# Routing stretch of a state-space mixer with top-1 experts: centred router weights, one-hot rows on three engines, opening fetch from the list, filler matmuls

## What was changed

- The mean over the 256 columns is taken off the router weights in the kernel: `router_mean` by a matmul with ones, `router_c` on GpSimd. So the logits need no term with the tokens' mean: VectorE's two steps with it and two of GpSimd's go, and one column group of the small weight product.
- The small weight product moves from step 9 to step 12 of `block_a`, and a matmul of ones (`router_sums`) comes at step 7.
- The low one-hot rows: before, rows 0 to 23 on VectorE and 24 to 31 on GpSimd. After, 0 to 15 on VectorE, 16 to 27 on ScalarE as relu(1 - |lo - lane|) in three groups of four, and 28 to 31 on GpSimd. VectorE still makes all of `slot_r`.
- The opening fetch takes its indices from the list `ids` itself, without the copy to `id_in`.
- TensorE gets filler matmuls on a bank that nothing reads: 8 after the mixer, 3 at each of several steps of the routing, and 16 in place of 12 behind the list.

```diff
+                if k == 1:
+                    pool.wait_ge(s_rm, 1)
+                    pool.tensor_tensor(router_c[:], w_mix_s[:, :, 0:NE],
+                                       router_mean[:].unsqueeze(1).to_broadcast([P, KC, NE]),
+                                       ALU.subtract).then_inc(s_rcw, 1)
...
-            pool.tensor_tensor(by_block(router_term[:]), all_e(neg_mean[:]), all_rows(sums_r[:, 0, :]),
-                               ALU.mult).then_inc(s_rp, 1)
             pool.tensor_tensor(ROUTER, ROUTER, all_e(std[:]), ALU.mult).then_inc(s_rp, 1)
-            pool.wait_ge(s_rp, 2)
-            pool.tensor_tensor(ROUTER, ROUTER, by_block(router_term[:]), ALU.subtract).then_inc(s_rp, 1)
-            pool.wait_ge(s_rp, 3)
-            pool.tensor_tensor(ROUTER, ROUTER, all_rows(sums_r[:, 1, :]), ALU.add).then_inc(s_rp, 1)
+            pool.wait_ge(s_rp, 1)
+            pool.tensor_tensor(ROUTER, ROUTER, all_rows(sums_r[:]), ALU.add).then_inc(s_rp, 1)
...
-            for r in range(HOT[-1].start, NR):
+            for r in range(HOT_G.start, HOT_G.stop):
                 last = pool.tensor_scalar(lo_hot[:, r, :], lane[:], lo_f[:, r:r + 1], None, ALU.is_equal)
...
-            fetch(0)
+            for h in range(2):
+                pool.indirect_dma_start(fetched[:, h, :], None, scratch[:, :],
+                                        bass.IndirectOffsetOnAxis(ap=ids[:, h:h + 1], axis=0)).then_inc(s_in, 16)
+            pool.sem_inc(s_idc, 1)
...
+            act.wait_ge(s_yc, 1)
+            act.activation(router_mean[:], YROUTE[:, 0:NE], ACT.Copy, scale=1.0 / D).then_inc(s_rm, 1)
...
+            act.wait_ge(s_pos, 1)
+            for n, r0 in enumerate(range(HOT_S.start, HOT_S.stop, 4)):
+                far = far_v[:, r0 - HOT_S.start:r0 - HOT_S.start + 4, :]
+                for r in range(4):
+                    last = act.activation(far[:, r, :], lane[:], ACT.Abs, bias=lo_f[:, r0 + r:r0 + r + 1], scale=-1.0)
+                last.then_inc(s_hota, 1)
+                act.wait_ge(s_hota, n + 1)
+                act.activation(lo_hot[:, r0:r0 + 4, :].rearrange("p r c -> p (r c)"), far.rearrange("p r c -> p (r c)"),
+                               ACT.Relu, bias=1.0, scale=-1.0).then_inc(s_hots, 1)
...
+            def router_sums():
+                for k in range(KC):
+                    last = pe.matmul(YROUTE[:, 0:NE], ones[:], w_mix_s[:, k, 0:NE], start=(k == 0), stop=(k == KC - 1))
+                last.then_inc(s_yc, 1)
...
-                if i == 9:
+                if i == 7:
+                    router_sums()
+                if i == 12:
                     output_weights()
...
+            def idle(count):
+                for _ in range(count):
+                    one(bank[5][:, 0:P], ones[:], ones[:])
+
+            idle(8)
+            for n in range(2, R_COUNT - 1, 2):
+                pe.wait_ge(s_rt, n)
+                idle(3)
             pe.wait_ge(s_const, 13)
             pe.wait_ge(s_rt, R_COUNT)
...
+            for n in range(2, 10, 2):
+                pe.wait_ge(s_rt, R_COUNT + n)
+                idle(3)
...
-            for _ in range(12):
-                one(bank[5][:, 0:P], ones[:], ones[:])
+            idle(16)
...
-            link(dve.tensor_tensor(by_block(prob[:]), all_e(NEG_MEAN2), all_rows(sums_r[:, 0, :]), ALU.mult))
-            link(dve.tensor_tensor(by_block(pick[:]), ROUTER, by_block(prob[:]), ALU.add))
-            link(dve.tensor_tensor(by_block(logits), by_block(pick[:]), all_e(RSTD2), ALU.mult))
+            link(dve.tensor_tensor(by_block(logits), ROUTER, all_e(RSTD2), ALU.mult))
...
-                if n < len(HOT) - 1:
+                if n < HOT_V:
```

More of the change, by code:

```diff
@@ L93, in ssm_moe_kernel @@
         prefer = sb("prefer", [P, NE])
-        sums_r = sb("sums_r", [P, 2, NE])
+        sums_r = sb("sums_r", [P, NE])
+        router_mean = sb("router_mean", [P, NE])
+        router_c = sb("router_c", [P, KC, NE])
         tiles_i = sb("tiles_i", [P, NE], I32)
@@ L114, in ssm_moe_kernel @@
         xe = gate_cols[:, 14 * TT:16 * TT].rearrange("p (h d) -> p h d", h=2)
+        far_v = gate_cols[:, 16 * TT:16 * TT + 12 * P].rearrange("p (r c) -> p r c", c=P)
         slot_v = gate_cols[:, 0:NR * NSLOT].rearrange("p (r s) -> p r s", r=NR)
@@ L148, in ssm_moe_kernel @@
         chunk_w = sb("chunk_w", [P, L, S])
-        router_term = sb("router_term", [P, NR, NE])
         stats = sb("stats", [P, L, NB, 6])
@@ L193, in ssm_moe_kernel @@
         s_ycs = sem("s_ycs")
+        s_rm = sem("s_rm")
+        s_rcw = sem("s_rcw")
         s_bm = sem("s_bm")
@@ L235, in ssm_moe_kernel @@
         s_hotp = sem("s_hotp")
+        s_hota = sem("s_hota")
+        s_hots = sem("s_hots")
         s_slot = sem("s_slot")
@@ L260, in ssm_moe_kernel @@
         HOT = [slice(0, 4), slice(4, 8), slice(8, 16), slice(16, 24), slice(24, 32)]
+        HOT_V, HOT_S, HOT_G = 3, slice(16, 28), slice(28, 32)
         block = ctx.enter_context(nc.Block())
         QI = L // 4
-        EXP_COUNT = 5
-        R_COUNT = 13
+        EXP_COUNT = 3
+        R_COUNT = 11
         ROUTER = rows[:, :, :, :].rearrange("p b i w -> p i b w")[:, :, :, D:D + NE]
-        NEG_MEAN2 = rows[:, :, :, :].rearrange("p b i w -> p i b w")[:, :, :, CM]
         RSTD2 = rows[:, :, :, :].rearrange("p b i w -> p i b w")[:, :, :, CS]
@@ L286, in ssm_moe_kernel @@
         YCAT = bank67[:, 1, 0:D]
-        YROUTE = bank67[:, 1, D:D + (KC + 2) * NE]
+        YROUTE = bank67[:, 1, D:D + (KC + 1) * NE]
         def wait_apart(engine, *waits):
@@ L579, in _ @@
             block_a(L - 4, 0, True)
-            act.wait_ge(s_yc, 1)
+            block_a(L - 3, 1, True)
+            act.wait_ge(s_yc, 2)
             act.copy(w_ext[:, :, D:D + NE], YROUTE[:, 0:KC * NE].rearrange("p (m e) -> p m e", e=NE))
-            act.copy(sums_r[:], YROUTE[:, KC * NE:(KC + 2) * NE].rearrange("p (n e) -> p n e", e=NE))
+            act.copy(sums_r[:], YROUTE[:, KC * NE:(KC + 1) * NE])
             act.copy(ycat[:], YCAT).then_inc(s_ycs, 1)
-            block_a(L - 3, 1, True)
             block_a(L - 2, 0, True)
@@ L782, in output_weights @@
                 pe.wait_ge(s_bm, 1)
-                router = [w_mix_s[:, k, 0:NE] for k in range(KC)]
+                pe.wait_ge(s_rcw, 1)
                 one(YCAT, ab_t_s[:], cd_t_s[:])
                 stationary = [[w_out_t_s[:, k, m * P:(m + 1) * P] for k in range(KC)] for m in range(KC)]
-                stationary += [[ones[:]] * KC, [b_out_m[:, k, :] for k in range(KC)]]
+                stationary += [[b_out_m[:, k, :] for k in range(KC)]]
                 for n, lhs in enumerate(stationary):
                     for k in range(KC):
-                        last = pe.matmul(YROUTE[:, n * NE:(n + 1) * NE], lhs[k], router[k],
+                        last = pe.matmul(YROUTE[:, n * NE:(n + 1) * NE], lhs[k], router_c[:, k, :],
                                          start=(k == 0), stop=(k == KC - 1))
@@ L869, in _ @@
                         pe.wait_ge(s_hot, n + 1)
-                if r == HOT[-1].start:
+                if HOT_S.start <= r < HOT_S.stop and (r - HOT_S.start) % 4 == 0:
+                    pe.wait_ge(s_hots, (r - HOT_S.start) // 4 + 1)
+                if r == HOT_G.start:
                     pe.wait_ge(s_hotp, 1)
@@ L1062, in block_b @@
                     if upto == 2:
-                        dve.wait_ge(s_rp, 4)
+                        dve.wait_ge(s_rp, 2)
                     x1 = rows[:, :, bass.ds(i - 2, 1), 0:CM].rearrange("p b o d -> p b (o d)")
```

## The computation

```python
x = x + attn(layernorm(x))        # x: (2, 2048, 256)
x = x + ffn(layernorm(x))

def attn(x):
    u = x @ W_in + b_in                       # 64 states
    gate = sigmoid(x @ W_gate + b_gate)
    h[t] = h[t-1] @ A + u[t] @ Bm             # scan over time
    y = (h @ C.T + u @ D.T) * gate
    return y @ W_out + b_out

def ffn(x):
    probs = softmax(x @ router_w.T)           # 8 experts
    mask = one_hot(argmax(probs), 8)
    h = square(relu(x @ expert_fc[e]))        # 256 -> 1024
    return (h @ expert_proj[e].T) * mask      # of the chosen expert
```

## Baseline

| what | value |
|---|---|
| median of 3 runs | 437.84 us (436.4 to 438.99) |
| profiled execution, its own time | 436.53 us |
| span of its trace | 434.9 us |
| PE busy | 384.4 us (88%) |
| DVE, ACT, POOL busy | 264.0, 211.7, 235.7 us |
| mean granted TensorE clock | 0.954 of full speed |
| ACT pass over 128x512 (L647, L651) | 595 and 632 ns each |

### Its profile

How to read it: one execution, slowest core, us unless ns; L and a number is a source line. 1 busy time by engine, 2 the same in 40 slices (tenths; PEclk the granted TensorE clock), 3 DMA queues, 4 the chain that set the end, 5 groups by cost and what they waited for, 6 DMA issues and landing times.

```text
span 434.9 us, 8824 instructions
## 1 busy us (share of the span) xinstructions
PE 384.4 (88%) x2867; PEld 352.0 (81%) x2868; DVE 264.0 (61%) x533; ACT 211.7 (49%) x409; POOL 235.7 (54%) x247
## 2 busy tenths in 40 slices
PE   4699999989998148899999999999999999999980
PEld 2388888867776038899999999999999999999970
DVE  1768554446778792465666765765666766576660
ACT  2255736425343200656545857455646854664440
POOL 3273663724344064666854687754773773676331
PEclk9999999999999755899999999999999999999995
DMA  7930000000222700134341151441441152102110
GB/s 220 363 141 2 2 2 0 2 0 2 100 100 88 270 39 25 28 120 167 122 147 37 49 186 61 137 155 37 127 138 44 41 201 66 31 25 61 33 42 20
DMA packets 13728, 37.29 MB, mean 86 GB/s; under 512 B 2572, under 2 KB 8079, under 8 KB 11664
## 3 DMA queue, kind: packets, MB, share of 16 engines
q1 hardware_dynamic: 9648, 26.90, 17.7%
q0 software_dynamic: 4064, 10.20, 8.2%
HBM read 28.53 MB, written 9.60 MB: 88 GB/s over the span
## 4 chain that ended last, share of the span: by engine, by line
PE 72%; issue 8%; DVE 6%; ACT 6%; POOL 3%; DMA 2%; DVEq 1%; SPq 0%; POOLq 0%; ACTq 0%
PE bank L694 20%; PE bank L695 18%; PE bank L696 18%; PE bank L699 5%; ACT wh L639 3%; PE bank L881 2%; DVE gate L1177 2%; PE bank L771 2%; ACT gate L647 2%; PE bank L738 2%; POOL wh L430 2%; DMA rows<-x_in_dram 1%; DVE bank L1190 1%; PE bank L809 1%; PE bank L769 1%
## 5 line engine op out<-in xcount | busy, mean ns | idle before, releaser
L694 PE MATMUL bank<-xe_h,wl 128*128 128x256 f32 x320 | 91.5, 286 | 2.7 <-DVE xe_l L1183 1.7
L694 PE MATMUL bank<-wh,hid_l 128*128 128x256 f32 x320 | 91.5, 286 | 0.0
L696 PE MATMUL bank<-xe_h,wh 128*128 128x256 f32 x320 | 90.7, 283 | 0.0
L695 PE MATMUL bank<-xe_l,wh 128*128 128x256 f32 x320 | 90.6, 283 | 0.0
L695 PE MATMUL bank<-wl,hid_h 128*128 128x256 f32 x320 | 89.8, 281 | 0.0
L696 PE MATMUL bank<-wh,hid_h 128*128 128x256 f32 x320 | 89.8, 281 | 0.0
L647 ACT ACTIVATE gate<-bank 128x512 f32<-128x512 f32 x80 | 47.6, 595 | 78.2 <-PE bank L696 77.4
L1190 DVE SCALAR_TENSOR_TENSOR bank<-bank,gate 128x512 f32<-128x512 f32 x80 | 55.9, 699 | 44.3 <-ACT gate L647 44.0
L383 POOL TENSOR_TENSOR wl<-wraw,wh 128x1024 fp32r<-128x1024 f32 x28 | 67.2, 2426 | 1.8 <-ACT wh L639 1.6
L694 PEld LDWEIGHTS bank<-xe_h,wl 128*128 128x128 f32 x320 | 61.8, 193 | 3.8 <-DVE xe_l L1183 1.9
L695 PEld LDWEIGHTS bank<-xe_l,wh 128*128 128x128 f32 x320 | 61.6, 192 | 0.0
(11 more groups left out here) (187 smaller groups left out, 717.4 us busy)
## 6 DMA issues: line engine op xcount, KB each, us to landing
wraw<-fc_dram SPq DMA_DIRECT2D x8, 1024.0 KB, 4.8
wraw<-proj_dram SPq DMA_DIRECT2D x8, 1024.0 KB, 5.0
x_rows<-rows SPq DMA_DIRECT2D x4, 1064.0 KB, 4.1
rows<-x_in_dram SPq DMA_DIRECT2D x8, 512.0 KB, 7.4
fetched<-x_rows,id_in POOLq DMA_INDIRECT x44
out_dram<-gate,id_out POOLq DMA_INDIRECT x40
place_s<-place_dram SPq DMA_DIRECT2D x1, 264.0 KB, 6.3
w_gate_s<-w_gate_dram SPq DMA_DIRECT2D x1, 256.0 KB, 6.2
```

What stands on the lines that cost most here:

```text
L694: pe.matmul(dst, lhs[1], rhs[0], start=start, stop=False)
L695: pe.matmul(dst, lhs[0], rhs[1], start=False, stop=False)
L696: return pe.matmul(dst, lhs[0], rhs[0], start=False, stop=stop)
```

## Timing with the edit

Change in run time: -0.54%.

| | kernel before | changed kernel |
|---|---|---|
| median | 437.35 us (435.81 to 439.6, 11 runs) | 434.98 us (433.16 to 437.7, 11 runs) |
| ratio to before, 95% interval | 1 | 0.9946 (0.9922 to 0.997) |
| span of the profiled execution | 434.9 us | 433.1 us |
| mean granted TensorE clock | 0.954 | 0.968 |

What follows compares the result with a forecast made beforehand. One chain between mixer and expert tiles (VectorE routing, GpSimd one-hot rows, TensorE's last eight matmuls, first fetch) was taken to hold up everything; 0.9 + 2.7 + 0.6 + 1.3 = 5.5 us saved gave 432.3 us, range 429.8 to 435.6.

Steps and rivals of the forecast that it cites:

- moves the end almost one for one: Between sequence mixer and expert tiles: TensorE is nearly always busy afterwards, so time saved there should shorten the whole almost equally.
- VectorE's two links gone: In the routing chain: two VectorE links of about 0.45 us each go, saving 0.9 us.
- One-hot rows on three engines: In the routing: VectorE ends last near 163.2, TensorE follows with 1.9 or 1 us; 2.3 to 3.2 us saved, 2.7 counted.
- The opening fetch: Fetch of the first tile: it loses a copy and a wait, saving 0.3 to 1 us, 0.6 counted.
- counter-case: Routing and mixer: clock stays 1.2 GHz, fillers overrun by 2 us, router handshakes stall TensorE; 439 us; chance of slower 0.03.
- The clock in the first tile: First tile's opening: fillers hold 2.4 GHz, saving 1.9 us, plus 0.7 in routing matmuls; half counted, 1.3 us.
- The mixer as neutral: In the sequence mixer: the moved router matmuls should cost or save nearly nothing.

## Afterwards

### Why the prediction was wrong

- **The step that failed** is the claim that what the routing saves moves the end almost one for one. By the end of the first tile the changed kernel was 4.00 us ahead (transposes at 182.42 us against 186.42), at the last tile 1.78 us (416.92 against 418.70). So 2.2 us went in a stage that the diff does not touch in its instructions. A second step was mis-sized, the work from the positions to the list of ids, where the one-hot rows are made and multiplied: 1.1 us for a forecast of 2.7. That is why the lead was 4.0 us at its best and not the forecast 5.5.
- **The main cause** of the small gain, with 1.7 us its largest single term, is where the operands of the experts' matmuls lie. Three small router tensors took 64 bytes a partition more, so the token operands (xe, hid) moved from 64 beyond a multiple of 128 bytes to a multiple of 128, where the even experts' weights already lay. From then on these experts' matmuls started every 120 ns in place of 113 to 118, and a tile of theirs took 12.17 us in place of 11.79. With the old addresses put back and all else of the change kept, such a tile took 11.78 us, the lead at the last tile was 3.44 us in place of 1.78, the span of the trace 431.4 us in place of 433.1, and the kernel took 432.51 us, ratio 0.9909 (0.9873 to 0.9944) in place of 0.9946 (0.9922 to 0.997). So 1.7 of the 2.2 us are the addresses. With the weights of all experts 64 bytes apart from the tokens modulo 128 the kernel took 429.79 us, where the kernel before took 438.1 beside it: ratio 0.9816.
- **The other 0.5 us** is lost with either placement, between the end of the first tile and the start of the fourth (210.87 us before; 207.35 in the changed kernel and 207.34 with the old addresses). In the last 8 us of that stretch the chain of waits runs over ScalarE's casts of the next weights and VectorE's normalising of the next tokens, and not over TensorE's matmuls. Why the lead shrinks there no run shows.
- **The rival, a longer TensorE program**, is out: the kernel before with all 36 added fillers kept tiles of 11.78 us, and the changed kernel without them kept 12.17.
- **VectorE's two links gone: 0.9 us forecast.** From the first link to the positions it took 12.19 us before (144.00 to 156.19) and 10.98 after (144.24 to 155.22): 1.2 us. The forecast 0.9 came, and 0.3 more: from the one-hot choice to the first use of the counts it took 2.35 us before (150.37 to 152.72) and 2.07 after (149.68 to 151.75), with the counting matmuls at 2.4 GHz. It could have been more: the 18 filler passes ahead of them held the first one up, which started 0.45 us after the choice (150.13) and not 0.14 (150.51).
- **One-hot rows on three engines: 2.3 to 3.2 us forecast, 1.1 measured.** (The forecast's own terms, 167.5 less 163.2 less 1.9 or 1.0, give 2.4 to 3.3.) From the positions to the list it took 11.32 us before (156.19 to 167.51) and 10.20 after (155.22 to 165.42). GpSimd took 5.6 us for an estimate of 4.6, ScalarE 5.6 (155.22 to 160.83) for 6, VectorE was done at 162.2 us, and none of them was the last. Mis-sized was TensorE's share: I let it follow VectorE with its last eight matmuls. But low one-hot rows 8 to 15 are released only at 160.06 us, and by then 24 of the 32 matmuls are left; at 1.2 GHz they took 5.33 us. This was to be had from the row that shows eight in 1.89 us: 24 make 5.7.
- **The opening fetch: 0.3 to 1 us forecast.** From the list to the rows being ready it fell from 6.36 us to 5.44, so 0.9 us, the upper end. But the transposes waited for the fillers, 32 passes in 6.00 us, and from list to transposes only 0.3 us were left (6.41 to 6.10). The clock of these passes: granted 0.50 until 170 us, 0.87 from 170 to 171, 1.00 from 171 on. The prediction had this hold-up as its counter-case, with 2 us; it is real, with 0.6 us (171.52 less 170.86). Behind the transposes another 0.3 us came back, as the first matmul followed 2.01 us after them and not 2.34.
- **The clock in the first tile: 1.9 us if it holds, half of it counted.** It held in the trace (granted clock 1.00 from 175 to 180 us in place of 0.67). With the fillers alone taken out the first tile took 10.2 us from its first matmul to the next transposes, with them 8.7: 1.5 us, and the 0.3 us behind the opening transposes belong to it as well. In the kernel before, the fillers alone took the median from 436.65 us to 435.08. In the changed kernel the whole time shows no such gain: the median is 434.94 us without them (ten runs) and 434.98 with them (eleven), and the trace without them is of the slowest of its runs (span 434.5; the ten go from 432.1 to 434.5). What they are worth there, on balance, stays open. In the one-hot matmuls, 160 to 165 us, the granted clock was 0.50 in spite of the fillers; in the 5 us ahead of them TensorE had been busy for 1.37 us. The Trainium skill, "TensorE: Matmul & The Clock Gate", section "What's actually happening", calls the throttled state the default that activity releases; the granted clock of 0.50 there and of 1.00 from 175 us on agrees.
- **The mixer as neutral:** right, the routing began at 144.24 us in place of 144.00.
- **The range** (429.8 to 435.6 us) held 434.98 us, but near its slow end, and for a reason that the argument did not have: the routing gave 2.7 us (first matmul of the first tile at 173.53 in place of 176.26) and the clock in the first tile 1.3 more, and 2.2 were given back later. With the one-hot term and the one-for-one claim both off, that the time still fell inside is partly luck.

### What to carry to other kernels

Before you compare two versions of a kernel whose TensorE never rests, compare the spacing of matmuls that the diff does not touch; if it moved, look at what moved in memory. A few values more or fewer in a small tensor shift every tensor allocated behind it, so pin the large operands' addresses, or set the offset between stationary and moving operand on purpose and time both ways. When work is spread over more engines to free one, count at the clock of that stretch what the engine behind them still has to do from the last release on, and give fillers no more time than the wait that they are to cover.

### What the runs showed of the hardware

- Split fp32 matmuls of 128x256, each with its weight load, at the full granted clock: one every 113 to 118 ns where stationary and moving operand start 64 bytes apart modulo 128, one every 120 ns where they start at the same place modulo 128. The eight kernels traced have four placements between them and all agree, for even and odd experts, and the effect goes from one parity to the other with pads of 64 bytes. Most tiles differ by 0.3 to 0.4 us in about 12; the last tile of an expert differs by less (259.72 to 272.62 us before, 12.90, against 12.94 in the changed kernel). In every fast case the weights lay at a multiple of 128 bytes and the tokens 64 beyond one; the reverse was not run, so the relation is the simplest account and not the only one. Whether one read waits for the other, and which, no run shows, nor why the spacing inside the faster tiles changes between 113 and 118 ns, nor whether 32 bytes would do. It wasn't tried in the mixer.
- The Trainium skill, "SBUF — State Buffer", section "Who interferes with whom", gives TensorE two read ports that are independent, one for the moving operand and one for weight loads. Here one and the same tile took 11.65 us or 11.94 with only its weights moved by 64 bytes, and slow tiles came with the tokens at either place. This speaks against full independence of the two, though no run shows where they meet; for the time the measurement decides.
- By the Trainium skill, "TensorE: Matmul & The Clock Gate", section "Wait — 56ns, not 53.3ns?", matmuls back to back start every N / 2.4 GHz + 2.5 ns, an estimate of 109 ns for 256 columns. The closest steady spacing seen here is 113 ns.
- GpSimd's one-hot row, 1.15 us each with eight of them (9.21 us), took 1.40 us each with four (5.59 us), while ScalarE made one-hot rows too; why, no run shows. It cost nothing here, as TensorE was the last.
